# Order and layout of the expert weight loads, and place of the gate logits, in the last stage of a fused graph and mixture-of-experts kernel

## The diff under test

The weights of the expert layer lie in memory so that the 512 numbers of a partition (both blocks of 128 rows) are contiguous, 2 KB in place of two runs of 1 KB; the kernel's launch code reorders the array. `load_we` issues all 8 weight loads and then the 8 bias rows, where it alternated, and the weight loads of each pair of tiles have a semaphore of their own, on which that pair's `graph_expert` waits. On TensorE `graph_logits` moves from between the two pairs of the third weight product to ahead of both; on VectorE `graph_pick` moves from behind the first pair's bias, sum and statistics to ahead of them. The padding stores share another semaphore, and three unused or merged ones go.

```diff
--- before.py
+++ after.py
@@ -288,7 +288,6 @@
 
         consts_in = sem("consts_in")
         early_in = sem("early_in")
-        padded = sem("padded")
         rank_read = sem("rank_read")
         wqk_in = sem("wqk_in")
         mask_in = sem("mask_in")
@@ -367,7 +366,7 @@
         y_ready = sem("y_ready")
         ys_out = [sem(f"ys_out{s}") for s in range(2)]
 
-        we_in = [sem(f"we_in{s}") for s in range(2)]
+        we_in = [[sem(f"we_in{s}{pair}") for pair in range(2)] for s in range(2)]
         x1_in = sem("x1_in")
         adjc_in = [sem(f"adjc_in{s}") for s in range(2)]
         yg_in = [sem(f"yg_in{s}") for s in range(2)]
@@ -405,8 +404,6 @@
         ysum_done = sem("ysum_done")
         out_done = sem("out_done")
         sp_held = sem("sp_held")
-        pe_held = sem("pe_held")
-        act_held = sem("act_held")
         dve_held = sem("dve_held")
         pool_held = sem("pool_held")
 
@@ -515,7 +512,7 @@
 
                 for e in range(E0):
                     row = sp.value_load(pad_i[0:1, e:e + 1], min_val=0, max_val=ROWS - P)
-                    sp.dma_start(xs_dram[ds(row, P), :], zero[:, :]).then_inc(padded, 16)
+                    sp.dma_start(xs_dram[ds(row, P), :], zero[:, :]).then_inc(rows_zeroed, 16)
 
             def load_c(g):
                 wait(sp, half_sum, g.n)
@@ -538,8 +535,7 @@
             looped(sp, 24, FI - 1, stage_f)
             straight(FI - 1, FI, stage_f)
             all_scattered(GROUPS)
-            sp.wait_ge(padded, 16 * E0)
-            sp.wait_ge(rows_zeroed, 32)
+            sp.wait_ge(rows_zeroed, 16 * (E0 + 2))
             straight(FI, FI + 5, stage_f)
             for g in range(GROUPS - XS, GROUPS):
                 sp.wait_ge(x1_n1_out[g % XS], 32 * (g // XS + 1))
@@ -563,14 +559,17 @@
                 wait(sp, out_mm, 2 * (g.n - 1))
                 wait(sp, out_done, g.n - 1)
                 sp.sem_inc(sp_held, 1)
-                for j in range(GT):
-                    for b in range(2):
-                        q = 2 * j + b
-                        e = sp.value_load(pick_i[q:q + 1, g.slot:g.slot + 1], min_val=0, max_val=E1 - 1)
-                        sp.dma_start(we_sb[:, g.slot, j, b], we[ds(e, 1), :, :].rearrange("e (k p) n -> p (e k) n", p=P)
-                                     ).then_inc(we_in[g.slot], 16)
-                        sp.dma_start(beg[g.slot][b * NODES:(b + 1) * NODES, j],
-                                     be[ds(e, 1), :].to_broadcast([NODES, D])).then_inc(beg_in[g.slot], 16)
+                graphs = [(j, b) for j in range(GT) for b in range(2)]
+                experts = []
+                for j, b in graphs:
+                    q = 2 * j + b
+                    experts.append(sp.value_load(pick_i[q:q + 1, g.slot:g.slot + 1], min_val=0, max_val=E1 - 1))
+                    sp.dma_start(we_sb[:, g.slot, j, b].rearrange("p k n -> p (k n)"),
+                                 we[ds(experts[-1], 1), :, :].rearrange("e p n -> p (e n)")
+                                 ).then_inc(we_in[g.slot][j // 2], 16)
+                for e, (j, b) in zip(experts, graphs):
+                    sp.dma_start(beg[g.slot][b * NODES:(b + 1) * NODES, j],
+                                 be[ds(e, 1), :].to_broadcast([NODES, D])).then_inc(beg_in[g.slot], 16)
 
             def stage_c(nxt2, nxt, prev, prev2):
                 def body(h, par):
@@ -1230,7 +1229,7 @@
 
             def graph_expert(g, pair):
 
-                pe.wait_ge(we_in[g.slot], 16 * 2 * GT * (g.used + 1))
+                pe.wait_ge(we_in[g.slot][pair], 16 * GT * (g.used + 1))
                 pe.wait_ge(n3T_ready, 2 * g.n + pair + 1)
                 wait(pe, ysum_done, 2 * (g.n - 1) + pair + 1)
                 for j in range(2):
@@ -1259,11 +1258,10 @@
                         n3_transposes(gp)
                     if cur:
                         times_adj(g, 2)
-                        times_w(g, 2, (0,))
                     if prev:
                         graph_logits(gp)
                     if cur:
-                        times_w(g, 2, (1,))
+                        times_w(g, 2)
                     if prev2:
                         graph_expert(gpp, 1)
                 return body
@@ -1852,13 +1850,12 @@
                         finish(gpp, 0)
                     if prev:
                         graph_sum(gp)
+                    if prev:
+                        graph_pick(gp)
                     if cur:
                         add_bias(g, 2, (0,))
                         add_x3(g, 0)
                         stats_x3(g, 0)
-                    if prev:
-                        graph_pick(gp)
-                    if cur:
                         add_bias(g, 2, (1,))
                         add_x3(g, 1)
                         stats_x3(g, 1)
@@ -1942,7 +1939,7 @@
         gw=[give(f"in_gw{i}", w) for i, w in enumerate((L1_gnn_W1, L1_gnn_W2, L1_gnn_W3))],
         gb=[give(f"in_gb{i}", row(b)) for i, b in enumerate((L1_gnn_b1, L1_gnn_b2, L1_gnn_b3))],
         wg1=give("in_wg1", L1_ffn_Wg), bg1=give("in_bg1", row(L1_ffn_bg)),
-        we=give("in_we", L1_ffn_We), be=give("in_be", L1_ffn_be),
+        we=give("in_we", np.asarray(L1_ffn_We).reshape(E1, KD, P, D).transpose(0, 2, 1, 3).reshape(E1, P, KD * D)), be=give("in_be", L1_ffn_be),
         const=give("in_const", shape_constants()),
     )
     out = nc.dram_tensor("out", (TOKENS, D), F32, kind="ExternalOutput").ap()
```

## The program it belongs to

```python
x = x + L0_gnn(layernorm(x), adj, ...)
x = x + L0_ffn(layernorm(x), ...)            # 8 experts, two for each token
x = x + L1_gnn(layernorm(x), adj, ...)       # relu(A(xW1)+b1), relu(A(.W2)+b2), A(.W3)+b3
x = x + L1_ffn(layernorm(x), Wg, bg, We, be)

def L1_ffn(x, Wg, bg, We, be):               # x (128, 64, 256), We (16, 256, 256), be (16, 256)
    scores = softmax(mean(x, axis=1) @ Wg + bg)
    idx = argmax(scores)                     # one expert for each graph
    gate = scores[idx]
    y = einsum('bsd,bdo->bso', x, We[idx]) + be[idx][:, None, :]
    return gate * y
```

## Baseline

| what | before |
|---|---|
| time, median of 3 runs | 1509.58 us (1501.21 to 1513.42) |
| the profiled execution: time, span | 1513.72 us, 1512.0 us |
| granted clock of TensorE, mean | 0.924 |
| PE busy | 1274.1 us (84%) |
| DVE busy | 796.2 us (53%) |
| ACT busy | 530.0 us (35%) |
| POOL busy | 566.8 us (37%) |
| DMA traffic | 222.33 MB, mean 147 GB/s |
| packets, all; under 2 KB | 188740; 163968 |
| weight loads (in_we) | 128 issues of 256 KB |

### Its profile

How to read it: one execution, slowest core, us unless ns; L and a number is a source line. 1 busy time by engine, 2 the same in 40 slices (tenths; PEclk the granted TensorE clock), 3 DMA queues, 4 the chain that set the end, 5 groups by cost and what they waited for, 6 DMA issues and landing times.

```text
span 1512.0 us, 28447 instructions
## 1 busy us (share of the span) xinstructions
PE 1274.1 (84%) x7190; PEld 1026.8 (68%) x7191; DVE 796.2 (53%) x2186; ACT 530.0 (35%) x1084; POOL 566.8 (37%) x712
## 2 busy tenths in 40 slices
PE   7989896988999679999999999597776887678843
PEld 4545554876788568888888888485655666556632
DVE  2788875667344224444444444365654566555632
ACT  3656553522232122323322233143333333334320
POOL 3546785345544760233202200543443334433100
PEclk9999997999999889999999999898988899888976
DMA  9656755444655573344324311324555445554343
GB/s 288 194 175 194 214 178 177 139 147 143 209 170 183 167 216 113 101 139 139 94 96 136 97 54 54 94 84 123 157 159 183 139 136 163 178 167 129 113 124 115
DMA packets 188740, 222.33 MB, mean 147 GB/s; under 512 B 34176, under 2 KB 163968, under 8 KB 188672
## 3 DMA queue, kind: packets, MB, share of 16 engines
q1 hardware_dynamic: 150016, 129.29, 27.6%
q0 software_dynamic: 38656, 92.30, 20.1%
HBM read 159.00 MB, written 62.52 MB: 147 GB/s over the span
## 4 chain that ended last, share of the span: by engine, by line
PE 40%; SPq 12%; DMA 5%; issue 4%; DVE 2%; POOL 1%; ACT 0%; DVEq 0%; POOLq 0%
PE bank L1112 24%; PE bank L1240 5%; DMA work<-in_we 5%; SPq L572 4%; PE bank L1202 4%; SPq L569 4%; SPq L570 4%; PE bank L1136 2%; PE bank L1188 2%; PE bank L1214 1%; PE bank L1104 1%; POOL work L753 1%; DVE work L1749 0%; DMA work<-xs_dram 0%; DVE work L1756 0%
## 5 line engine op out<-in xcount | busy, mean ns | idle before, releaser
L880 ACT ACTIVATE hsT_hi<-bank 128x512 fp32r<-128x512 f32 x135 | 80.7, 598 | 375.0 <-PE bank L1136 372.2
L1240 PE MATMUL bank<-work 128*64 128x256 f32 x512 | 88.5, 507 | 123.8 <-DMA work<-in_we 123.8
L1673 DVE TENSOR_TENSOR work<-bank,work 128x512 f32<-128x512 f32 x135 | 93.3, 691 | 181.4 <-PE bank L1112 91.1
L1112 PE MATMUL bank<-w_hi,xsT_hi 128*128 x540 | 183.9, 422 | 0.0
L1202 PE MATMUL bank<-gw_sb,work 128*128 128x256 f32 x768 | 180.9, 385 | 0.0
L1112 PE MATMUL bank<-w_lo,xsT_hi 128*128 x540 | 171.7, 400 | 0.0
L1112 PE MATMUL bank<-w_hi,xsT_lo 128*128 x540 | 169.2, 395 | 0.0
L1202 PEld LDWEIGHTS bank<-gw_sb,work 128*128 128x128 f32 x768 | 141.3, 190 | 17.6 <-ACT work L938 0.2
L1240 PEld LDWEIGHTS bank<-work 128*64 128x64 f32 x512 | 44.7, 181 | 159.7 <-DMA work<-in_we 106.2
L665 POOL DMA_DIRECT2D w_hi<-in_w x48 | 35.6, 758 | 298.3 <-PE bank L1112 296.4
L612 POOL TENSOR_TENSOR ve<-mv,cst 128x4 f32<-128x4 f32 x64 | 13.5, 211 | 348.1 <-DVE mv L1771 250.2
(11 more groups left out here) (187 smaller groups left out, 2318.5 us busy)
## 6 DMA issues: line engine op xcount, KB each, us to landing
work<-in_we SPq DMA_DIRECT2D x128, 256.0 KB
work<-in_w POOLq DMA_DIRECT2D x48, 512.0 KB, 5.6
w_hi<-in_w POOLq DMA_DIRECT2D x48, 512.0 KB, 5.6
work<-xs_dram SPq DMA_DIRECT2D x135, 128.0 KB, 2.1
ys_dram<-work SPq DMA_DIRECT2D x135, 128.0 KB, 1.7
work<-in_x SPq DMA_DIRECT2D x16, 512.0 KB, 5.6
x_dram<-work SPq DMA_DIRECT2D x16, 512.0 KB, 3.0
n_dram<-work SPq DMA_DIRECT2D x16, 512.0 KB, 3.4
```

What stands on the lines that cost most here:

```text
L880: act.activation(hsT_hi[:, i.slot], bank[0][:, :], ACT.Copy).then_inc(hsT_hi_ready, 1)
L1112: mm = pe.matmul(to, a[:, k * P:(k + 1) * P], w[:, ds(w_columns + k * n, n)], start=(a is hi and w is w_hi and k == 0), stop=(a is lo and ...
L1240: mm = pe.matmul(bank[6 + pair][rows, j * D:(j + 1) * D], n3T[:, g.slot, 2 * pair + j, k, rows], we_sb[:, g.slot, 2 * pair + j, b, k], sta ...
L1673: dve.tensor_tensor(h_sb[:, i.slot], bank[4 + i.slot][:, :], g_sb[:, i.slot], ALU.mult).then_inc(h_done, 1)
```

## On the chip

The edit saved 5.8% of the run time.

The kernel after the change took 1421.86 us, median of 4 runs (1419.96 to 1423.24), against 1509.53 us of the kernel before on the same chip: a ratio of 0.9425, 95% interval 0.9384 to 0.9466. The profiled execution took 1423.24 us with a span of 1421.6 us.

The account below looks back on a forecast made before the run. The weights' loop bounds the 31.1 us pass; without it, TensorE's 23.4 us plus about 2 us given back make 25.3 us. Saving 87 us in 15 passes and about 5 at the drain: 1509.6 - 92 = 1418 us, range 1398 to 1445.

Parts of the forecast that it names:

- a pass of 25.3 us: Last stage, one start of expert products to the next: 25.3 us, 5.8 us less than 31.1, 87 us in 15 passes.
- The 5 us for the drain: At the drain: about 5 us saved, beside the 87 us from 15 passes.
- The weights leave the chain: Last stage: earlier weight loads and pick together save more than 7.7 us a group, so weights no longer set the pass.
- the 7.7 us of idle time in each group: TensorE's idle time for expert weights in each of 16 groups, 123.8 us in all, forecast to leave the pass.
- the halves: First four weights go out after about 5 us; their pair can start about 10 us after the pick instead of 18.6.
- a loop that the bias rows, issued last, would close: Bias rows land about 19 us after the pick; finish, sum, logits and pick close a loop of about 25 us.
- The two terms: New loop: about 19 us from pick to bias rows' landing, then finish, sum, logits and pick; about 25 us in all.
- The floor of TensorE: TensorE's own work in a last-stage pass, towards which the pass falls: 31.1 - 7.7 = 23.4 us.
- the first product might shrink as the clock rises: First expert product on TensorE: its 3.5 us may also shrink with a rising clock; no size given.
- the sum (23.4 + 2): Forecast pass: TensorE's own 23.4 us plus about 2 us given back for node sum and bias rows, put at 25.3.
- The wait for the node sum: TensorE now waits for the node sum before the logits; part of the about 2 us given back.
- The slower outcome: Early logits and pick stall TensorE and convolution a microsecond more than 7.7 us a pass: about 1525 us; chance 0.02 slower.

## Afterwards

### Why the prediction was right

**Main cause.** The kernel fell from 1509.5 to 1421.9 us because the wait of TensorE for the picked experts' weights, 123.8 us before and 7.2 us after, left the chain that sets the pass of the last stage. It took both new orders: with the weight loads put ahead of the bias rows alone the kernel took 1451.0 us, with only the logits and the pick moved ahead it took 1451.2 us (before, on that chip: 1512.0 us), and with both orders, but one semaphore for all eight loads and runs of 1 KB, 1426.1 us, the ratio of the whole change (0.9427 and 0.9425). The pass of the stage fell from 30.8 to 25.2 us, 84.9 us in 15 passes, and up to 981 us, where the stage begins, both kernels have executed the same 4918 products.

**The size.** I forecast 1418 us and a pass of 25.3 us for 31.1; measured were 1421.9 us and 25.2 us for 30.8, or 84.9 us in 15 passes where I had put 87. The 5 us for the drain were 3.9 us at the first pick and 1.6 us behind the last. That the pass was met within 0.1 us is partly luck, as the next two points show.

**The weights leave the chain.** I held that the last of eight weight loads would go out after about 10 us instead of 13.9, that the pick would come 3 us earlier, and that the first four weights would let their pair start about 10 us after the pick instead of 18.6; together more than the 7.7 us of idle time in each group. The outcome is as forecast: three waits for weights are left. But by my own figures all eight weights gained only 3.9 + 3 = 6.9 us, and it took the halves (8.6 + 3) to pass 7.7. The halves carried nothing, and the orders alone did it, because the issue shrank more than I had put: from the first read to the start of the last weight load SyncE took 8.8 us in a pass of the kernel after (1198.52 to 1207.31), 9.1 us with runs of 1 KB. A bias row between two weight loads had cost about 0.7 us with its gaps, (13.9 - 9.1) / 7, and not the 0.48 us of its issue. The 5.1 us gained there and the 3.2 us by which the pick came earlier when it was moved alone make 8.3 us, and 8.0 us with runs of 1 KB. By these figures the weights' loop would be about 22.7 us, an estimate (0.4 to the first read, 8.8 of issue, 4.65 of landing as before, 8.8 from there to the pick), so something else had to close the loop first. The runs show it: the orders save 61 us each alone and 86 us together, not 122.

**What closes the new loop.** I gave back 2 us a pass for a loop that the bias rows, issued last, would close. Such a loop is there, 24.8 us from pick to pick, but I named the wrong last link: the output's store goes out behind the bias rows in the same queue, and `finish`, which adds the bias rows and writes the output, waits for it because there is one output buffer. With a second output buffer the kernel took 1396.5 us and a pass 23.5 us; with the store only moved ahead of the bias rows it took 1437.2 us and a pass 26.0 us, as the rows then landed last. So the bias rows as I had them, with TensorE's chain, give 23.5 us and a time under my range of 1398 to 1445 us; the 1.7 us that the store adds, which I had not counted, made up the difference. The two terms were off against each other as well: I had about 19 us from the pick to the last landing and about 6 from there to the next pick, where a pass of the kernel after (1198.06 to 1222.90) has 20.3 and 4.6. The queue as a whole is what binds: with the bias rows not loaded at all the kernel took 1372.2 us, 22.2 us a pass.

**The floor of TensorE.** I took 31.1 - 7.7 = 23.4 us as its own work. That was too high, since the rows it came from ran at a granted clock of 0.88. With the bias rows not loaded, the stage ran at 1.00 from 1082 to 1320 us, the level of 2.4 GHz, and needed 22.2 us a pass, with TensorE busy for 231.1 of those 238 us. I had said that the first product might shrink as the clock rises, and it did: the expert products of a group's first pair, which began right after TensorE's wait of about 7 us before, took 3.68 us at a granted clock of 0.50, the level of 1.2 GHz, and 1.95 us at 1.00 after the change, where TensorE came to them from other products. All expert products together fell from 88.5 to 68.3 us. Part went back behind the new wait for the node sum: after 3.6 us of it (at 1196.30) the 16 weight products that follow took 5.4 us at a granted clock of 0.68, after 1.15 us of it (at 1221.13) 3.7 us. TensorE's busy time in the whole kernel fell by 16.8 us with the same number of products. My 23.4 us was a term of the sum (23.4 + 2); too high as it was, it did no harm only because the queue's loop lay above it.

**The wait for the node sum.** I expected that TensorE would wait for it ahead of the early logits; it does, for 44.8 us. Most of it is no cost of the early logits but the place where the queue's loop shows: with the bias rows not loaded the same wait is 12.4 us. The slower outcome, stalls worth more than 7.7 us a pass, did not come.

**The parts that carry nothing.** The halves, a semaphore for the four weight loads of each pair of tiles, were counted in the forecast, and the runs of 2 KB in place of 1 KB were not; neither had a measurable effect. In all but 3 cases TensorE comes to the expert products only after the loads are in, so an earlier first half is not used. For the runs, the Trainium skill, "DMA: Bandwidth & Descriptors", section Specifications, puts the least transfer for line rate at 512 B, which both 1 KB and 2 KB exceed. By that nothing was to be had, and the kernel with runs of 1 KB agrees (ratio 0.9427 to 0.9425), though the weights' landing was off the chain there and its rate was not tested by itself. The Trainium skill, "DMA: Bandwidth & Descriptors", section Queues, rings and completion order, says that on each DMA engine the descriptors of a queue are consumed in ring order. No run here tests that by itself; what the traces show is that the transfer issued last landed late whichever it was, rows of 64 KB after 5.02 us and a store of 512 KB after 5.09 us in two passes, over the stage 3.9 to 8.1 and 4.0 to 6.6 us.

### What to carry to other kernels

When a wait for a load closes a loop over iterations, write down the whole loop, with the issue time of the queue in it, and then the next loop through the same queue: moving transfers out of the first one puts them into the second. Here every small load behind the important ones still put 0.65 us between them and the store that an engine waited for. A second buffer at the end of the queue was worth 25 us, a change of order there cost 12.

### What the runs showed of the hardware

- SyncE took 1.1 to 1.2 us for most weight loads whose address comes from a picked number (two steps of the read, 0.28 and 0.16 us, the issue 0.33 us, and gaps), 9.3 us for eight, and 0.65 us for one bias row whose number was already in a register.
- Each 64 KB of bias rows cost the queue longer to issue (0.47 us) than 256 KB of weights in 2 KB runs (0.33 us); in 1 KB runs the weights took 0.37 us.
- The granted clock from 1082 to 1320 us went 0.89, 0.96, 1.00 and 1.00 as the pass fell from 30.8 (before) over 25.2 (after) and 23.5 (two output buffers) to 22.2 us (no bias rows), so taking idle time out gave back some busy time as well.
